# Rebuilding the two entry layers of a twelve-layer cross-attention kernel

**Trace summary.** How to read it: one execution, slowest core, us unless ns; L and a number is a source line. 1 busy time by engine, 2 the same in 40 slices (tenths; PEclk the granted TensorE clock), 3 DMA queues, 4 the chain that set the end, 5 groups by cost and what they waited for, 6 DMA issues and landing times. The chain is left out here.

```text
span 1966.9 us, 43831 instructions; the slowest of 8 cores (1952.2 to 1966.9 us)
## 1 busy us (share of the span) xinstructions
PE 1760.9 (90%) x14573; PEld 1434.2 (73%) x14573; DVE 1220.3 (62%) x3344; ACT 1172.9 (60%) x2908; POOL 305.8 (16%) x666
## 2 busy tenths in 40 slices
PE   5889899899989989989975899899899989989986
PEld 3678678678768867867863688678678768768864
DVE  2557567567657656756743566567567567656754
ACT  1656566566666666656632666666566566666653
POOL 1012112201201211220111012112202201201210
PEclk9989999999999999999986999999999999999997
DMA  6263433424326244342303352443523425245220
GB/s 169 66 152 72 104 95 83 116 70 96 87 69 151 55 101 116 78 113 76 87 8 74 79 137 60 101 111 80 116 77 87 94 72 130 55 101 130 66 69 2
DMA packets 125994, 177.32 MB, mean 90 GB/s; under 512 B 43216, under 2 KB 70736, under 8 KB 123472
## 3 DMA queue, kind: packets, MB, share of 16 engines
q1 hardware_dynamic: 91104, 126.18, 27.4%
q10 hardware_dynamic: 34672, 48.34, 9.5%
HBM read 54.85 MB, written 0.07 MB: 28 GB/s over the span
## 5 line engine op out<-in xcount | busy, mean ns | idle before, releaser
L985 ACT ACTIVATE Ms<-Ms,nmax 128x512 f32<-128x512 f32 x720 | 514.5, 715 | 325.3 <-DVE nmax L884 320.5
L884 DVE CUSTOM_DVE_ANT_0 Ms<-SC,cap 128x512 f32<-128x512 f32 x720 | 468.1, 686 | 95.0 <-PE SC L1230 92.8
L1243 PE MATMUL TR<-ident,Ms 128*128 128x128 f32 x2880 | 378.6, 274 | 31.1 <-ACT PT L1039 28.5
L1243 PEld LDWEIGHTS TR<-ident,Ms 128*128 128x128 f32 x2880 | 328.5, 141 | 101.1 <-issue 78.1
L1229 PE MATMUL SC<-K,Z 128*128 128x512 f32 x720 | 331.0, 460 | 45.7 <-DMA Z<-Zw 24.2
L1268 PE MATMUL PV<-PT,V 128*64 128x128 f32 x5760 | 354.2, 276 | 0.0
L1268 PEld LDWEIGHTS PV<-PT,V 128*64 128x64 f32 x5760 | 310.7, 137 | 30.1 <-issue 30.1
L862 DVE COPY PT<-TR 128x512 f32<-128x512 f32 x360 | 245.0, 681 | 67.5 <-PE TR L1243 66.2
L1230 PE MATMUL SC<-K,Z 128*128 128x512 f32 x720 | 286.8, 398 | 0.0
L1039 ACT ACTIVATE PT<-TR 128x512 f32<-128x512 f32 x360 | 208.4, 579 | 38.5 <-issue 18.9
L610 POOL COPY rx<-rinv 128x256 f32<-128x256 f32 x180 | 71.6, 398 | 1020.5 <-DVE rinv L854 1020.5
(11 more groups left out here) (165 smaller groups left out, 2319.5 us busy)
## 6 DMA issues: line engine op xcount, KB each, us to landing
Z<-Zw SPq DMA_DIRECT2D x720, 128.0 KB, 2.4
K<-Kw SPq DMA_DIRECT2D x192, 128.0 KB, 2.4
cqo_sb<-cqo ACTq DMA_DIRECT2D x11, 1024.0 KB, 7.5
wk_sb<-wk ACTq DMA_DIRECT2D x11, 512.0 KB, 5.3
wv_sb<-wv ACTq DMA_DIRECT2D x11, 512.0 KB, 6.5
ckv_sb<-ckv ACTq DMA_DIRECT2D x11, 512.0 KB, 5.3
wq_sb<-wq ACTq DMA_DIRECT2D x11, 512.0 KB, 5.3
wo_sb<-wo ACTq DMA_DIRECT2D x11, 512.0 KB, 5.2
```

What stands on the lines that cost most here:

```text
L884: dve.tensor_tensor_reduce(Ms[:, n % 2, h, :], SC[h][:, :], cap[:, s // NP, :], -SCALE, 3.0e38, ALU.add, ALU.min, nmax[:, n % 2, h:h + 1]) ...
L985: act.activation(Ms[:, n % 2, h, :], Ms[:, n % 2, h, :], ACT.Exp, scale=-1.0, bias=nmax[:, n % 2, h:h + 1], accum_out=rsum[:, n // G % 2, ...
L1243: mm = pe.transpose(TR[h][:, c * 128:c * 128 + 128], Ms[:, m % 2, h, c * 128:c * 128 + 128], ident[:, :])
```

**Old kernel.**

| | before |
|---|---|
| median of 3 runs | 1971.16 us (1968.42 to 2060.02) |
| the profiled execution's own time | 1968.66 us |
| its span on the slowest core | 1966.9 us |
| TensorE busy (PE, matmuls) | 1760.9 us, 90% |
| VectorE (DVE) busy | 1220.3 us, 62% |
| ScalarE (ACT) busy | 1172.9 us, 60% |
| GpSimd (POOL) busy | 305.8 us, 16% |
| granted TensorE clock, mean of the core | 0.963 |

**Reference program.**

```python
x = L0(x, ctx)                   # one-head cross attention, 32 context rows, residual
x = L1(ctx, x, mask, cmask)      # six layers of the step below
x = L2(x, ctx)                   # one-head attention, softmax over the tokens, layer norm
x = L3(ctx, x, mask, cmask)      # six layers again, other weights

def step(t, p):                  # 512 tokens of 128, 16 heads of 64, float32
    tn = ln(t, norm_g, norm_b)
    t = mha(tn, tn, skv, sq, sow, sob, tgt_mask) + t     # 512 keys
    tn = ln(t, norm_g, norm_b)
    t = mha(src, tn, ckv, cq, cow, cob, src_mask) + t    # 32 keys
    tn = ln(t, pg, pb)
    return t + (relu(tn @ w1 + b1) @ w2 + b2)
```

**Modification.** The AT tables get new places (mostly by a few tenths of a step). The five folds of the entry layers leave the steps; queries of tile 1 take steps 2 to 5 there. In the entry layers the first keys are written into K directly, as KB's were.

```diff
         "entry": {
-            ("FK",): 232, ("FT",): 332, ("FM",): 432, ("FX",): 532, ("FN",): 632,
+            ("Q", 1, 0): 231, ("Q", 1, 1): 331, ("Q", 1, 2): 431, ("Q", 1, 3): 531,
         },
...
-    return ([("T0", g, t) for t in range(QT)] + keys + values + [("Q", g, 0, i) for i in range(NQ)]
+    return ([("T0", g, t) for t in range(QT)] + keys[:1] + [("Q", g, 0, i) for i in range(NQ)] + keys[1:] + values
             + [("KB", g, i) for i in range(2)])
+
+
+FOLDED_IN_TAIL = {4: "FK", 5: "FT", 6: "FM"}
+FOLDED_AFTER = {("KA", 0, 1): "FM", ("KA", 0, 2): "FX", ("KA", 0, 3): "FN"}
```

```diff
-            sp.dma_start(w0_sb[:, :, :], w0).then_inc(ld_w0, 16)
-            sp.dma_start(w0kv_sb[:, :, :], w0kv).then_inc(ld_w0, 16)
-            sp.dma_start(cols0_sb[:, :], cols0).then_inc(ld_w0, 16)
-            sp.dma_start(rows0_sb[:, :, :], rows0.partition_broadcast(128)).then_inc(ld_w0, 16)
-            sp.dma_start(norm_sb[:, :, :], norms).then_inc(ld_w0, 16)
+            sp.dma_start(norm_sb[:, :, :], norms).then_inc(ld_norm, 16)
...
+                    act.dma_start(w0kv_sb[:, :, :], w0kv).then_inc(ld_w0, 16)
+                    act.dma_start(w0_sb[:, :, :], w0).then_inc(ld_w0, 16)
+                    act.dma_start(cols0_sb[:, :], cols0).then_inc(ld_biases, 16)
+                    act.dma_start(rows0_sb[:, :, :], rows0.partition_broadcast(128)).then_inc(ld_biases, 16)
```

```diff
+            def norm_factors(last, eps):
+
+                e = ROOTED[last]
+                pool.wait_ge(ln_mv, AGGREGATED[last] + 1)
+                pool.sem_inc(pool_passed, 1)
+                pool.tensor_scalar(vpe[:, :], mv[:, :, 1], eps, None, ALU.add).then_inc(ln_vpe, QT)
+                pool.wait_ge(ln_vpe, e + 1)
+                pool.tensor_tensor(rstd[:, :], vpe[:, :], neghalf[:, :].to_broadcast([128, QT]), ALU.pow).then_inc(ln_rstd, QT)
...
                 if g:
-                    for t in range(QT):
-                        norm_factor(("N2", g, t), EPS2)
-                for t in range(QT):
-                    norm_factor(("T0", g, t), EPS)
+                    norm_factors(("N2", g, QT - 1), EPS2)
+                norm_factors(("T0", g, QT - 1), EPS)
```

```diff
+            def keep_busy(products):
+
+                for _ in range(products):
+                    pe.matmul(TR[1][:, 0:128], ident[:, :], ident[:, :], start=True, stop=True)
...
             def second_attention(g):
                 d1 = 13
+                pe.wait_ge(ld_w2, 64)
+                pe.wait_ge(fold_copied, len(PARTS) * ENTRIES.index(g) + 3)
+                keys_values(PV[:, 0:SK], PV[0:SK, D:2 * D], w2kv_sb)
                 for t in range(QT):
                     pe.wait_ge(res_ready[t], results(g - 1, t) + 3)
-                pe.wait_ge(ld_w2, 64)
                 turn_tokens().then_inc(pe1, 1)
-                pe.wait_ge(dve1, d1 + 1)
-                queries_keys_values(w2_sb, w2kv_sb).then_inc(pe1, 1)
+                keep_busy(3)
+                pe.wait_ge(dve1, d1 + 3)
+                pe.matmul(SC[0][:, :], w2_sb, xT, start=True, stop=True).then_inc(pe1, 1)
+                keep_busy(2)
                 pe.wait_ge(dve1, d1 + 4)
                 pe.matmul(SC[1][0:SK, :], kT1, qT1, start=True, stop=True).then_inc(pe1, 1)
+                entry_fold("FX", g)
+                keep_busy(6)
                 pe.wait_ge(dve1, d1 + 8)
                 for t in range(QT):
                     mm = pe.matmul(ACC[:, t * D:t * D + D], p1T[:, t * 128:t * 128 + 128], v1, start=True, stop=True)
                 mm.then_inc(pe1, 1)
+                entry_fold("FN", g)
+                keep_busy(24)
...
             def step(g, s, n, own):
+                attend(g, s, n, own)
+                if g + 1 in ENTRIES and s - own in FOLDED_IN_TAIL:
+                    pe.wait_ge(ot_ready, (4 * NP * g + own) // G)
+                    entry_fold(FOLDED_IN_TAIL[s - own], g + 1)
+                if g in LASTS and 2 <= s - own < 9:
+                    if s - own == 2:
+                        pe.wait_ge(pt_ready[1], 4 * NP * g + own)
+                    keep_busy(3)
```

```diff
+                if 2 <= s <= own + 1 and (s - 1) % G == 0:
+                    k = (n - 1) // G - 1
+                    if k >= 1:
+                        pe.wait_ge(ot_ready, k)
+                    if s == G + 1 and g in ENTRIES:
+                        pe.wait_ge(fold_copied, len(PARTS) * (1 + ENTRIES.index(g)))
+
+                    pe.wait_ge(rx_ready, k + 1)
+                    for a in range(G):
+                        mm = pe.transpose(PV[:, 256 + 128 * a:256 + 128 * a + 128],
+                                          rx[:, k % 2, a, :, :].rearrange("p h d -> p (h d)"), ident[:, :])
+                    mm.then_inc(r_turned, 1)
                 if s < own:
...
                     for h in range(2):
                         pe.wait_ge(pt_ready[h], n - 1)
-                    if k >= 1:
-                        pe.wait_ge(ot_ready, k)
-
-                    pe.wait_ge(rx_ready, k + 1)
-                    for a in range(G):
-                        mm = pe.transpose(PV[:, 256 + 128 * a:256 + 128 * a + 128],
-                                          rx[:, k % 2, a, :, :].rearrange("p h d -> p (h d)"), ident[:, :])
-                    mm.then_inc(r_turned, 1)
+                    pe.wait_ge(r_copied, k + 1)
```

More of the change, by code:

```diff
@@ L49 @@
 TAIL = 10
+LOADS = ((2, 7), (8, 9))
 AT = {
@@ L152, in next_names @@
         names.update({("Q1", i): ("Q", g + 1, 1, i) for i in range(NQ)})
-    names.update({(part,): (part, g + 1) for part in PARTS})
+    if g + 1 not in ENTRIES:
+        names.update({(part,): (part, g + 1) for part in PARTS})
     return names
@@ L170, in places @@
             yield at, ("V", g, QT - 1, place[1])
-        elif place[0] == "Q" and (1 if g in ENTRIES else 2) <= place[1] < tiles_of(g):
+        elif place[0] == "Q" and place[1] < tiles_of(g):
             yield at, ("Q", g, place[1], place[2])
@@ L174, in places @@
         for place, at in table["entry"].items():
-            yield at, (place[0], g, *place[1:])
+            if place[1] < tiles_of(g):
+                yield at, ("Q", g, *place[1:])
     if goes_on(g):
@@ L249, in count_all @@
                     split[name] = halves[0]
-                    halves[0] += 1 + (name[0] == "KB")
+                    halves[0] += 1 + (name[0] != "Q")
         turns[g] = list(used)
@@ L381, in build @@
         ld_w0, ld_w2 = sem("ld_w0"), sem("ld_w2")
+        ld_ctx, ld_biases, ld_norm = sem("ld_ctx"), sem("ld_biases"), sem("ld_norm")
+        ctx_products = sem("ctx_products")
         ld_wk, ld_wq, ld_wv, ld_wo = sem("ld_wk"), sem("ld_wq"), sem("ld_wv"), sem("ld_wo")
@@ L441, in product_view, with layers_placed, wait_folded @@
             return spare(name)[half(r), 0:READY * pairs].rearrange("p (n k) -> p n k", n=pairs)
+        def layers_placed(g):
+            return sum(1 for gg in range(g + 1) if gg not in ENTRIES)
+        def wait_folded(eng, g):
+            eng.wait_ge(fold_copied, len(PARTS) * (1 + ENTRIES.index(g)))
         def times_placed(name):
@@ L522, in entry, with load_feedforward, load_folds_and_queries, load_rest @@
                 for name in entry_fills(g):
-                    if name[0] == "KA":
-                        place_keys(name)
                     if name[0] == "Q":
                         place_queries(name)
-            def step(g, s, n, own):
+                if g:
+                    load_feedforward(g)
+            def load_feedforward(g):
+                wait_read(sp, ("FO", g - 1, QT - 1))
+                sp.dma_start(ffw_sb[:, :, :], ffw[g]).then_inc(ld_ff, 16)
+                sp.dma_start(cols_sb[:, :], cols[g]).then_inc(ld_ff, 16)
+                sp.wait_ge(bias_added[QT - 1], BIAS[("T0", g, QT - 1) if goes_on(g - 1) else ("T2", g - 1, QT - 1)])
+                sp.dma_start(rows_sb[:, :, :], rows[g].partition_broadcast(128)).then_inc(ld_rows, 16)
+            def load_folds_and_queries(g):
+                if g - 1 in ENTRIES:
+                    wait_folded(sp, g - 1)
+                else:
+                    wait_read(sp, ("FN", g - 1), ("FM", g - 1))
+                sp.dma_start(ckv_sb[:, :, :], ckv[g]).then_inc(ld_c, 16)
+                sp.dma_start(cqo_sb[:, :, :, :], cqo[g]).then_inc(ld_c, 16)
+                if g > 1:
+                    wait_read(sp, *[("Q", g - 2, QT - 1, i) for i in range(NQ)])
+                sp.dma_start(wq_sb[:, g % 2, :, :], wq[g]).then_inc(ld_wq, 16)
+            def load_rest(g):
+                wait_read(sp, ("KB", g - 1, len(KEYS["KB"]) - 1), ("V", g - 1, QT - 1, 1))
+                sp.dma_start(wk_sb[:, :, :].rearrange("p n (h d) -> p (n h) d", h=2), wk[g][:, :, 0, :]).then_inc(ld_wk, 16)
+                sp.dma_start(wv_sb[:, :], wv[g]).then_inc(ld_wv, 16)
+                if g > 1:
+                    sp.wait_ge(projected, 4 * NP * (g - 1) + 1)
+                sp.dma_start(wo_sb[:, g % 2, :, :], wo[g]).then_inc(ld_wo, 16)
```

(213 more changed lines are left out.)

63 lines of the change are left out of this document (36 added, 27 removed), and 53 rows, old and new, of the table AT.

**Estimate beforehand.** TensorE was taken to bound the steady layers, busy 90% of the span. Opening with lighter steps 13, passage with lighter steps 20, last tail 3 and steady layers 10 summed to 46 us saved, so 1925 us, range 1903 to 1950.

**Outcome.** Run time went down by 5.9%.

| | before | after |
|---|---|---|
| median time | 1970.06 us (4 runs) | 1857.91 us (4 runs) |
| the profiled execution's own time | 1968.66 us | 1850.43 us |
| its span on the slowest core | 1966.9 us | 1848.6 us |
| mean granted clock of that core | 0.963 | 0.992 |
| PE busy | 1760.9 us, 90% | 1737.2 us, 94% |

The change makes the kernel faster: the ratio is 0.941 (95% interval 0.935 to 0.947).

The account below looks back on a forecast made before the run.

Parts of the forecast that it names:

- The reciprocals turned ahead of the scores, 1 us a layer: Steady layers: turning reciprocals earlier frees VectorE, which is off the bound; 1 us from each of ten layers, 10 in all.
- My strongest counter-case: Identity products fail; reciprocals' turn holds TensorE back 0.2 us in some 180 groups, leaving about 1970 us; no separate chance.
- Entry layers, 3 us each for lighter steps: Entry layers' first steps: folds leave them for waits already there, 3 us with the opening and 3 with the passage.
- Opening, 10 us: Before layer 0's first scores at 54.4 us: separate weight waits, keys straight into K, earlier queries and moved folds save 10 us.
- Passage, 17 us: Up to layer 6's first scores, some 70 us: opening's changes and TensorE kept fed save 17, less 2 to 6 for products.
- last tail, 3 us: Last tail, 10.9 us busy near half clock: full clock would give at most 5 us, 3 taken.

**Why the prediction was wrong.**

I forecast 1925 us (1903 to 1950) and the kernel took 1857.91 us. The direction was right; of the 112 us I had 46. The main cause of the measured outcome is in the ten layers outside the two entries, where I had put 1 us a layer and the traces show 6.6 (66 of 113.6 us): the reciprocals turned ahead of the scores, together with places of the fills that keep GpSimd from holding them up. The second is the two entry layers' own steps, 31 us where I had put 6.

**The reciprocals turned ahead of the scores, 1 us a layer.** This is the step that failed. I held VectorE's wait for the copied reciprocals (68.0 us in 600) to lie off the bound, and so gave the order and all else in these layers 1 us a layer, where 6.6 went. The order alone, in the kernel before, makes it slower by 1 to 3%: a middle layer (first capping of scores to that of the next) takes 163.9 us in place of 161.3, because TensorE now holds the scores back for a 0.40 us copy on GpSimd, which stands behind a norm's root that waits for VectorE. With the order put back and all else of the change kept, a middle layer takes 157.0 us, and with both 154.5. So the order costs 2.6 us a layer in the kernel before with its old places, and gives 2.5 in the changed kernel with the new ones.

**The new places, which I gave no term.** I read the shifts in the tables as small, "a few tenths of a step", and left them out of the sum. With the old places the changed kernel's undisturbed cores take 1911 to 1919 us in place of 1843 to 1849, so that some 70 us hang on them once the order is the new one. Moving one of them alone in that kernel, the root of the second norm from just ahead of GpSimd's copy to just behind it, brought 1860 to 1868 us: TensorE's two waits a layer, 1.9 us each, were gone. My strongest counter-case had the right mechanism, TensorE held back at the turned reciprocals, but spread it as 0.2 us over 180 groups; it is 1.9 us in two groups a layer, and a place takes it away. What the new places would give in the kernel before, with the old order, was not run.

**What the 6.8 us of a middle layer are made of.** Middle layers that saw no half clock take 160.1 us before, 156.7 with all of the change but its new places, save that one, and 154.3 with all of it. So the order with that one place, and the loads, give 3.4 us, the other new places 2.4, and the rest, about 1, is clock. I had given the loads' move from ScalarE's queue to SyncE's no term either. Before, ScalarE issued three loads (1.4 us) just ahead of the copy of keys that the next layer's first scores need; with them gone and the old places kept, a tail at full clock takes 37.8 us in place of 38.8. That this 1 us is the loads' is read from rows, as no run moves them alone.

**Clock in the middle layers.** Before, short stretches at half the clock, 34 us in all, lay in the ten layers' own steps and tails, and 7 us afterwards (median core): the granted clock in the layer from 717 to 841 us was 0.99 and in the tail ahead of it 0.95, against 1.00 in most of the changed kernel. A tail at 0.96 there takes 38.9 us, one at 1.00 37.2. Over the traces a middle layer is about 0.5 us longer for each us at half clock, which puts the clock at some 13 of the 66 us (an estimate). The half clock shrank in all kernels that have the new entries, loads and identity products, to 12 us with the old places and to 9 us without the products; which of these does it was not isolated.

**Entry layers, 3 us each for lighter steps.** I credited the folds that left the early steps and did not see the 8.8 us that TensorE waits in step 10 for the second pair of tile 1's queries. With the queries placed early alone the kernel before took 1945.49 us, and each entry layer's own steps fell from 136 to 124.7 us: 23 of the 31 us. The other 9 came with the place of the second norm's root, which took them from some 125 to 120.4 us.

**Opening, 10 us; measured 2.9.** The first scores moved from 54.4 to 52.2 us. TensorE is busy 38.65 us in the first 58 us, against 32.91 before: the folds fill its waits, as the change makes them do, but keys, values, queries and folds still go in one row ahead of the first scores. No run takes this stretch apart, so that reason is argued from the rows alone.

**Passage, 17 us, and last tail, 3 us; measured 9.9 and 3.6.** The clock rose as I had assumed, to 0.95, but gave little: without the identity products the passage takes only 2.0 us more, so 8 of the 9.9 us are there without them, at a clock of 0.74. The last tail takes 2.4 us more without them, of the 3.6. In the Trainium skill, TensorE: Matmul & The Clock Gate, section "HAM oscillation — how this bites in real kernels", the penalty of a stretch at half the clock is half its length. For the tail of 38.9 against 37.2 us the trace agrees: 3.4 us of it were at half clock, and half of that is 1.7 us. In the passage it does not: without the products core 0 spent some 31 us more of it at half clock, an estimate of 15 us by that rule, and took 1.6 us longer (71.9 against 70.3). TensorE stood idle for 23 us of it there, and for 15 with the products, which take TensorE time themselves; how much of the small gain is due to either was not separated.

**What to carry to other kernels.**

When an instruction is moved ahead in the order of the engine that bounds the kernel, follow its operand back through every engine's own order: what stands in front of the small producer decides, and with the new order one place was worth 52 us here. An order and the places around it are one change: the order alone lost 1 to 3%, and with the new places it gained 2.5 us a layer. Small loads issued by an engine ahead of its work are part of that order too. A DMA-fed operand that is used in a fixed step has to be scheduled back from that step, and a single long wait in the trace (8.8 us here) shows one that is not.

**What the runs showed of the hardware.**

21 identity products in the last 29 us and 56 from the last exponentials of layer 5 to the first scores of layer 6, read by nobody, raised the granted clock from 0.66 to 0.85 and from 0.75 to 0.96 in windows around them on core 0, though TensorE stayed partly idle. The gain in time was small all the same, 2.0 us in the passage and 2.4 in the last tail.

GpSimd took its instructions in their order: a 0.40 us copy stood behind a 0.22 us operation that idled 2.91 us for VectorE, and TensorE idled 1.74 us for that copy. ScalarE's copy of the keys began 0.05 us after the last of three loads, issued in 0.33, 0.45 and 0.53 us, and had idled 0.85 us.
